# Attention stage of a two-layer graph kernel: what the maxima pieces wait for, where the query remainders are made, and how the row sums begin

### What is the reference?

```python
q = ...            # b, head, expert, token, 64
k = ...            # b, head, token, 64
v = jnp.einsum('bnsd,nod->bnso', sx, wv)
causal = jnp.where(jnp.tril(jnp.ones((s, s), bool)), 0.0, -jnp.inf)
scores = jnp.einsum('bnesd,bntd->bnest', q, k) * d ** 0.5 + causal
att = jax.nn.softmax(scores, axis=-1)
qkv = jnp.einsum('bnest,bntd->bnesd', att, v)
...
gs = jax.nn.softmax(jnp.einsum('bnsf,nef->bnse', out, gate_w) + gate_b, axis=-1)
mixed = jnp.einsum('bnsed,bnse->bnsd', out, gs)
hn = layernorm(mixed + resid, ln_g, ln_b)
```

### Which lines change?

Four things are done. The maxima pieces wait for the count of rounded halves (`x_half`, by ScalarE) and no longer for that of remainders (`x_read`, by VectorE). VectorE makes the query remainders, and the last step of the maxima of unit u + 2, after its first maxima pieces of the following unit's first step, where that unit has more than one step. The first two groups of a unit's sums are added together by one instruction in place of a copy and an add, except on GpSimd for the first block. The sums of experts and statistics of the first block, on VectorE, are made at step 1 in place of step 0 of the unit with three steps.

```diff
 def block_summed(u, k):
     ls, e = steps_of(u), UNITS[u][2]
+    if u > 1 and e == 1 and ls == 3 and k == 1 and UNITS[u - 2][1] == 0:
+        return block_weighed(u, 0)
+    if ls == 3:
+        return []
...
+    half_of = {x: i + 1 for i, x in enumerate(x for x in turn_of if x[0] in "kq")}
...
                 def row_max(u, i, s, c, w):          # TensorE
                     hp, b, e = UNITS[u]
-                    pe.wait_ge(x_read, max(turn_of["q", u], turn_of["k", hp, c]) + 1)
+                    pe.wait_ge(x_half, max(half_of["q", u], half_of["k", hp, c]))
...
                 def add_up(g):                       # VectorE, last two units
                     u, t, off, w = GROUPS[g]
+                    if t == 0:
+                        return
                     dve.wait_ge(e_ready, g + 1)
-                    dve.wait_ge(added, g)
...
-                    if t == 0:
+                    if t == 1:
+                        dve.wait_ge(added, g - 1)
                         dve.wait_ge(x_full, last_turn(u - 2) + 1)
-                        dve.tensor_copy(to, got).then_inc(added, 1)
+                        dve.tensor_tensor(to, pt[:, (g - 1) % PTS, :, :], got, ALU.add).then_inc(added, 2)
                     else:
+                        dve.wait_ge(added, g)
                         dve.tensor_tensor(to, to, got, ALU.add).then_inc(added, 1)
...
+                def finish_queries(u):               # VectorE
+                    if u + 3 < NU:
+                        queries(u + 3)
+                    if u + 2 < NU:
+                        maxima(u + 2)
...
                         for piece in max_pieces(u, k, 0):
                             row_max(u + 2, *piece)
+                        if k == 0 and u and steps_of(u) > 1:
+                            finish_queries(u - 1)
...
                         for x in late_turns(u, k):
-                            turn(*x)
+                            if x[0] == "k" or steps_of(min(u + 1, NU - 1)) == 1:
+                                turn(*x)
...
                     take_out(u)
-                    if u + 2 < NU:
+                    if u + 2 < NU and steps_of(u + 1) == 1:
                         maxima(u + 2)
...
                 def add_up(g):                       # GpSimd
                     u, t, off, w = GROUPS[g]
+                    paired = UNITS[u][1] > 0
+                    if t == 0 and paired:
+                        return
                     pool.wait_ge(e_ready, g + 1)
...
-                    if t == 0:
+                    if t == 1 and paired:
+                        if u >= 2:
+                            pool.wait_ge(x_full, last_turn(u - 2) + 1)
+                        pool.tensor_tensor(to, pt[:, (g - 1) % PTS, :, :], got, ALU.add).then_inc(added, 2)
+                    elif t == 0:
                         if u >= 2:
                             pool.wait_ge(x_full, last_turn(u - 2) + 1)
                         pool.tensor_copy(to, got).then_inc(added, 1)
```

### Where does the old version spend its time?

One profiled execution on the slowest core, in us unless ns is written; L12 is line 12 of the kernel. 1 busy time (PEld: TensorE's weight loads), 2 busy tenths in 40 slices (PEclk: granted clock), 3 DMA queues, 4 the chain that ended last, 5 costly groups with the idle time before them and its releaser, 6 DMA issues. The chain is left out here.

```text
span 3338.9 us, 45734 instructions
## 1 busy us (share of the span) xinstructions
PE 2947.3 (88%) x17338; PEld 1826.7 (55%) x17338; DVE 1936.2 (58%) x3688; ACT 1256.6 (38%) x1714; POOL 1774.8 (53%) x992
## 2 busy tenths in 40 slices
PE   7999897669997799999999999778999999999953
PEld 3467666458885455555555555445555555555532
DVE  3554764487743466666665661256666566575566
ACT  2232221355543233344344444323433444444433
POOL 0030020233320356788889899635687889888014
PEclk9999887889998799999999999889999999999976
DMA  9971200299980000000000000000000000000001
GB/s 391 423 254 42 63 1 0 84 283 282 276 147 19 1 1 1 1 1 1 1 1 1 1 4 1 1 1 1 1 1 1 1 1 1 1 1 1 1 9 35
DMA packets 63624, 195.21 MB, mean 58 GB/s; under 512 B 8243, under 2 KB 25009, under 8 KB 53426
## 3 DMA queue, kind: packets, MB, share of 16 engines
q1 hardware_dynamic: 38658, 147.98, 11.5%
q0 software_dynamic: 24752, 44.31, 7.4%
HBM read 188.86 MB, written 3.41 MB: 58 GB/s over the span
## 5 line engine op out<-in xcount | busy, mean ns | idle before, releaser
L2112 POOL TENSOR_TENSOR at_acc<-at_acc,at_pt 128x1024 f32<-128x1024 f32 (+3 forms) x674 | 1444.6, 2143 | 235.9 <-ACT at_pt L1874 156.6
L1874 ACT ACTIVATE at_pt<-at_psR 128x1024 f32<-128x1024 f32 (+3 forms) x776 | 701.2, 942 | 970.5 <-PE at_psR L1781 617.0
L1948 DVE TENSOR_REDUCE at_mx<-at_psR 128x2 f32<-128x1024 f32 x576 | 701.8, 1224 | 443.6 <-PE at_psR L1765 441.0
L1799 PE MATMUL at_psO<-at_pt,v 128*64 128x512 f32 (+3 forms) x3104 | 703.0, 574 | 2.1 <-DVE at_oT L1981 1.8
L1765 PE MATMUL at_psR<-at_khi,at_qhi 64*128 64x512 f32 (+3 forms) x1568 | 352.1, 445 | 96.2 <-DVE at_qlo L1933 39.9
L1799 PEld LDWEIGHTS at_psO<-at_pt,v 128*64 128x64 f32 x3104 | 191.8, 138 | 332.0 <-issue 230.3
L1765 PEld LDWEIGHTS at_psR<-at_khi,at_qhi 64*128 64x128 f32 x1568 | 155.3, 187 | 372.2 <-issue 305.4
L1316 PE MATMUL ga_acc<-h,ga_ring 128*128 128x257 f32 (+1 forms) x1352 | 304.4, 385 | 30.8 <-ACT ga_ring L1210 27.2
L1778 PE MATMUL at_psR<-at_qhi,at_klo 64*128 64x512 f32 (+2 forms) x1552 | 311.1, 395 | 22.8 <-ACT at_pt L1874 18.0
L1316 PEld LDWEIGHTS ga_acc<-h,ga_ring 128*128 128x128 f32 (+1 forms) x1352 | 257.2, 192 | 76.2 <-ACT ga_ring L1210 35.6
L1778 PE MATMUL at_psR<-at_qlo,at_khi 64*128 64x512 f32 (+2 forms) x1552 | 295.9, 375 | 0.0
(11 more groups left out here) (337 smaller groups left out, 3582.2 us busy)
## 6 DMA issues: line engine op xcount, KB each, us to landing
gc_rows<-in_adj SPq DMA_DIRECT2D x26, 1664.0 KB, 17.4
ga_rows<-in_adj SPq DMA_DIRECT2D x26, 1664.0 KB, 9.9
ga_ring<-in_adjT POOLq DMA_DIRECT2D x78, 512.0 KB, 23.6
gc_cols<-in_adjT SPq DMA_DIRECT2D x26, 1024.0 KB, 15.1
gc_ring<-in_adjT SPq DMA_DIRECT2D x26, 512.0 KB, 8.0
gc_ring<-in_adjT SPq DMA_DIRECT2D x13, 256.0 KB, 2.8
ga_ring<-in_adjT POOLq DMA_DIRECT2D x13, 256.0 KB, 8.9
out_x<-X SPq DMA_DIRECT2D x6, 512.0 KB
```

The costliest lines, as they stand in the source:

```text
L1799: ins = pe.matmul(columns(psO[lanes[l], :], g), v1[:, t, (2 * hp + l) * D:(2 * hp + l + 1) * D], packed(pt[:, g % PTS, l, 0:w], g), start= ...
L1874: act.activation(pt[:, g % PTS, :, 0:w], psR[:, slot_of["score", g] % SLOTS, :, 0:w], ACT.Exp).then_inc(e_ready, 1)
L1948: dve.tensor_reduce(mx[:, u % 2, :, s, c:c + 1].rearrange("p l o -> p (l o)"), got[:, :, 0:w], AX.X, ALU.max).then_inc(p1_read, 1)
L2112: pool.tensor_tensor(to, to, got, ALU.add).then_inc(added, 1)
```

### How long did it take before?

| | |
|---|---|
| median of 3 runs | 3338.88 us (3336.73 to 3345.92) |
| profiled execution | 3340.6 us, its span 3338.9 us |
| TensorE busy | 2947.3 us, 88% |
| VectorE busy | 1936.2 us, 58% |
| GpSimd busy | 1774.8 us, 53% |
| ScalarE busy | 1256.6 us, 38% |
| attention stage | about 1078 us to 3200 us of the span |

### What happened to the run time?

The edit saved 1.4% of the run time.

The changed kernel took 3295.26 us as the median of all four executions, the kernel before 3340.17 us on the same chip. One of the four, of 3727.7 us at a granted clock of 0.756 in place of 0.94, was in a slow state and is left out of everything that follows: the other three have a median of 3291.95 us, a ratio of 0.986 (95% interval 0.9837 to 0.9883), some 48 us less. The traces show spans of 3289.8 and 3338.9 us. TensorE's busy time over the whole span is nearly the same (2946.1 after, 2947.3 before). In the attention it is not quite: over 51 of the 52 units TensorE was busy for 1871.6 us after and 1880.2 us before, and idle for 106.4 and 150.2 us. Some 44 us of the gain there are waits, and some 9 us are the same work at a higher granted clock.

A forecast was written before the change was run, and what follows sets the result against it. The prediction took TensorE to bound the attention stage, with its waits as what can be won; 28 + 8 + 4 = 40 us gave 3299 us, between 3278 and 3322 us, with a 0.90 chance of faster by over 0.3%.

The forecast's parts named there:

- the first two terms: TensorE's waits in attention: 28 us from maxima pieces not waiting for query remainders, about 8 us from spreading first-block sums.
- the third: Paired adds on GpSimd: perhaps 4 us of TensorE's 18.0 us of waits for exponentials go.
- The stage is bound by TensorE, and the gain comes out of its waits: Attention, long units: TensorE is busy nearly all the time, so only its idle time, listed by its waits, can be won.
- 28 us from the wait of the maxima pieces for the query remainders: Unit starts: waiting only for ScalarE's rounded half takes VectorE's 692 ns off the path, 0.75 us in each of 38 waits.
- 8 us from the first block's sums over two steps: Short units: long waits, up to 7.5 us, come from VectorE's first-block work in one step; spreading returns about 8 us.
- 4 us from the paired adds, through TensorE's waits for exponentials: GpSimd drops about 48 copies, 50 us of work; it isn't the bound, so perhaps 4 us of TensorE's waits go.
- Nothing from the wait for the negated maxima at the change of heads: Change of heads, where the old order is kept: 19.1 us of waits sit mostly there, and no gain was counted.
- The strongest rival: First group's exponentials held up to 1.1 us longer stall ScalarE, costing TensorE about 1 us per unit: 3350 us; slower: 0.03.

### Why was the prediction right in its sum, and where its reasons were off?

The main cause of the measured gain of 48 us (3340.17 to 3291.95 us): at the start of a unit VectorE had four things to do one after another (query remainder, output, row maxima, reduce of the first maxima piece), and TensorE could not start its second maxima piece until the last of them had freed a PSUM slot. The change puts remainder and row maxima behind the reduce, and lets TensorE's pieces go without the remainder. With these two parts alone the kernel took 3303.34 us against 3338.2 us before, 34.9 us less. The second cause is one long stand of TensorE, 7.45 us, in the second unit of block 1 of each pair of heads: with the sums of the first block moved alone the kernel took 3324.78 us, 13.4 us less. The paired adds alone gave nothing (3340.12 us, ratio 1.0, 0.999 to 1.001). Added up (34.9 + 13.4 - 1.9) that is 46 us, and the whole change measured 48 us, with an interval of 39 to 54 us. The prediction had 40 us (28 + 8 + 4): the first two terms were too small and the third too large, so that the forecast of 3299 us came this close is in part luck.

- **The stage is bound by TensorE, and the gain comes out of its waits.** Right for the most part. Over 51 units its idle time fell by 44 us (150.2 to 106.4 us); its busy time fell too, by 9 us (1880.2 to 1871.6 us), for the same work at a higher granted clock, which the prediction did not count.
- **28 us from the wait of the maxima pieces for the query remainders, 0.75 us in each of 38 waits, since VectorE's 692 ns leave the path.** The size was near (34.9 us with the order changed too), the reason was not. The prediction read the name on the wait, "for `at_qlo`", as the price of that wait, and held the moved work on VectorE to be only harmless. With the wait changed alone the kernel took 3330.48 us, 7.7 us less, and 42 of the 52 units kept their length to 0.1 us: the waits for `at_qlo` (39.9 us) went, those for the reduce `at_mx` rose from 38.7 to 58.2 us, and 11.4 us for the rounded halves appeared. What counts is the path through VectorE to the reduce. With the new wait in place, taking the row maxima off that path gave 0.3 us in a long unit (kernel 3318.88 us), taking the remainders off it about 0.4 us (3306.15 us), both 0.7 us (3303.34 us). That the prediction's 0.75 us a unit came so close is partly luck: it is not the 0.69 us of the remainder, but 0.4 us of it plus the 0.3 us of the row maxima, and units of that gain make up only some 18 of the 34.9 us.
- **8 us from the first block's sums over two steps.** The reading was right, and the term too small: 13.4 us measured, 19.3 us in the two units of the trace. The trace had two waits of 7.5 us, and the term took only half of their 15 us. With the sums moved alone the wait there fell to 0.24 us, with 1.57 us of a new one a step later, and the clock was no longer lost in that unit. In the whole change it still was, in part (below), and the two units gave 15.5 us.
- **4 us from the paired adds, through TensorE's waits for exponentials.** Measured nothing (1.9 us more, within the noise). GpSimd was spared some 47 us of its 1774.8 us of work, and ScalarE's wait for it stayed (129.3 us before, 133.2 us with the adds alone). The wait that the term priced did fall, from 18.0 to 14.8 us. The step that failed is that a wait that goes is time won: TensorE's wait for masked maxima grew from 3.2 to 5.9 us in the second units of block 2, which became 5.2 us longer together, and the first units of block 5 became 3.0 us longer. Whether the longer hold of the first buffer did this stays open; it was not tried apart.
- **Nothing from the wait for the negated maxima at the change of heads.** Nearly right: 19.1 us before, 17.0 us after, the longest 14.0 and 13.2 us.
- **The strongest rival, a slower kernel since the first group's buffer is held longer.** It did not come: with the paired adds alone the time is unchanged within 0.1%. The second unit of block 2 grew, from 32.9 to 34.7 us with the whole change and to 35.4 us with the paired adds alone; but it grew to 33.7 us with the new wait and order and no paired adds, so the buffer is not all of it. The rival's price of 3350 us fits 48 us of cost set against the 40 us of gain (3347 us), not a cost beyond them.

The Trainium skill (Perfetto Trace Analysis, section "Optimization Strategy") advises to find the gaps of the engine that should be full and the semaphore that each one waits on, and adds that the same gap repeating can mean too few buffers for the next tile. The traces here agree with the first half only so far: the semaphore named was true for each gap, but behind it stood the reuse of one of three slots, as the run with the wait changed alone showed by its 58.2 us of waits for that reduce. That points to the second half; a fourth slot was not tried.

### What carries over to other kernels?

Before a wait is priced, follow the waiting engine to its next dependence on the same other engine: if that engine's sequence of work is unchanged, removing the wait only moves it, here by one slot of a ring of three. Put the work that frees a buffer of the bounding engine first, and work that nobody needs for a step (remainders, row maxima, sums) behind it; in the long units here such pieces, 0.69 and 0.39 us long, were worth 0.4 and 0.3 us each, less than their durations. A wait that shrinks on an engine is no gain yet either: the paired adds took 3.2 us off one and the time stayed. Several independent long tasks in one step of a short unit are worth spreading, since one stand there cost 9.7 us, as much as ten or more of the small gaps of 0.7 us.

### What did the runs show of the hardware?

The long stand cost more than itself. Windows of the kernel before and, below it, of the kernel with the sums moved alone (stretch: us, then busy us of each engine, then the granted clock as a share of full speed) cover the second unit of block 1:

```profile
1150.00:1182.00 32.00, 22.49 (x137) 13.51 (x138) 16.56 (x41) 7.31 (x13) 12.11 (x9) 0.79 0.00 1
2214.90:2246.90 32.00, 22.49 (x138) 13.29 (x136) 16.48 (x41) 7.24 (x13) 12.03 (x9) 0.79 0.00 1
```

```profile
1155.90:1178.20 22.30, 17.82 (x138) 10.85 (x136) 14.46 (x41) 7.13 (x13) 12.12 (x9) 1.00 0.00 1
2210.70:2233.00 22.30, 17.80 (x138) 10.92 (x136) 14.45 (x41) 7.12 (x13) 12.10 (x9) 1.00 0.01 1
```

After 7.45 us of standing TensorE ran for a part of the unit at the lower level, 1.2 in place of 2.4 GHz (granted clock 0.50 from 1161 to 1167 us): its busy time for the same matmuls is 22.49 us against 17.82 us. The whole unit is 9.7 us longer: 4.7 us of busy time, and 5.0 us of idle time, less than the 7.45 us of the stand, in part since 1.57 us came back a step later. The gaps at the long units' starts had no such effect: the granted clock was 1.00 from 1600 to 2000 us before and after.

The whole change did not keep the clock in these two units. The same unit there:

```profile
1148.50:1172.70 24.20, 20.25 (x138) 11.60 (x136) 14.65 (x46) 7.22 (x15) 11.05 (x8) 0.86 0.00 1
```

Its long stand is gone, and still the granted clock was 0.62 from 1161 to 1170 us, after TensorE had been idle for 1.66 us at one place and then in smaller gaps. Other units gained from the clock: the fourth unit of block 1 took 18.5 us at 1.00 after and 20.9 us at 0.92 before. Which gaps cost the clock and which don't was not worked out. By the Trainium skill (TensorE: Matmul & The Clock Gate, section "What's actually happening") the lower clock is the default state and activity releases it; both pairs of rows agree, 0.79 with the stand and 1.00 without.

On GpSimd the add of two fresh groups (128 by 1024) took 2376 ns, no more than a full-width add into the running sum, 2374 ns in the same trace (the mean of 2126 ns holds narrower ones too), so that the pair saved the whole of the copy's 1038 ns. Nor did that change the time.
